# Second attention's last set and the output projection by query tile, with its head and its row transfers reordered

### What does this kernel compute?

```python
x = x + _L0_attn_ref(_layernorm(x), ...)       # 32 heads of 16, 16 key/value heads, causal, with biases
x = x + _L0_ffn_ref(_layernorm(x), ...)        # NF4-quantised gated MLP, 512 -> 1376 -> 512
x = x + _L1_attn_ref(_layernorm(x), Wq, Wk, Wv, Wo)
x = x + _L1_ffn_ref(_layernorm(x), ...)        # block-scaled gated MLP, 512 -> 1792 -> 512

def _L1_attn_ref(x, Wq, Wk, Wv, Wo):           # 32 query heads of 16, 8 key/value heads
    q, k, v = heads(x @ Wq), heads(x @ Wk), heads(x @ Wv)
    q, k = _rope(q), _rope(k)
    scores = einsum('bkgqd,bkmd->bkgqm', qg, k) / np.sqrt(HEAD_DIM)
    attn = softmax(where(causal, scores, -inf))
    out = einsum('bkgqm,bkmd->bkgqd', attn, v).reshape(b, s, HIDDEN)
    return out @ Wo

def linear_dsv3(x, wq, w_scale):               # three of these, silu(g) * u between them
    xq, xs = act_quant(x)                      # absolute maximum of each token and 128 columns
    return (xq * xs) @ dequant(wq, w_scale).T
```

### What was edited?

Five things are altered. (1) The two f16 rows of the maxima go in two transfers instead of four, each to both halves of the stacked queries (both attentions). (2) TensorE's wait for `entered` in the first attention moves behind the first projections; these wait for the layer norm's low parts and, for the first one, for each piece of the weights (`weights` of `PrepareNF4` does nothing in the second attention). (3) In the second attention the third and fourth query projections, their evacuation, rotation and stacking move behind the first maxima's split and rows; one step of loads moves with them. (4) The last set of the second attention is written out by itself: its eight probability steps alternate between two pairs of banks in the order `ORDER`, values are weighed, turned back and normalised for each of the two query tiles, and the output projection is done by tile (`transpose(3)` and `transpose(4)` are the last set's rows of tile 0 and 1). (5) The scaled weights' scaling and splitting is redistributed over the sets, with the last unit's low parts behind the attention, and the front of the final network is cut into `sums` and `normalise`, the one of tile 0 within the attention; its waits for all weights become waits for single ones, and its PSUM banks are renamed.

```diff
-                N_ROWS = 16 * MROWS * 2
+                N_ROWS = 16 * MROWS
                 N_INIT = 2 * NKG + 2
                 LAST = NG - 1
                 K_BY_ACT, K_BY_DVE = (0, 1), (2, 3)
                 SUB = HH * NCH
                 AT_OUT, AT_BACK = 2 * NCH, 3 * NCH - 1 - (1 if NCH == 3 else 0)
...
-                AT_QUERY = (NCH + 2, SUB - 2) if NCH == 3 else (2, 4)
+                AT_QUERY = {(-1, NCH + 2): 2, (-1, SUB - 2): 3} if NCH == 3 else {(-1, SUB - 1): 2, (0, 3): 3}
+                FIRST_SPLIT = AT_BACK if NCH == 3 else AT_BACK - 1
...
+                TILED = NCH == 2
+                ORDER = [(0, 0), (0, 1), (1, 0), (1, 1), (2, 0), (3, 0), (2, 1), (3, 1)]
                 turns = [("S", 0, hh, t) for hh in range(HH) for t in range(NCH)]
-                for s in range(NG):
+                for s in range(NG - 1 if TILED else NG):
                     for hh in range(HH):
                         for t in range(NCH):
                             turns += ([("S", s + 1, hh, t)] if s < LAST else []) + [("T", s, hh, t)]
+                if TILED:
+                    turns += [("T", LAST, *at) for at in ORDER]
                 pair_of = {step: 2 if step[:2] == ("T", LAST) else n % 3 for n, step in enumerate(turns)}
+                if TILED:
+                    for n, at in enumerate(ORDER):
+                        pair_of["T", LAST, *at] = 1 + n % 2
...
-                uses += [("q", 2), ("q", 3), ("tm", 0, 0)]
-                for s in range(NG + 1):
+                uses += [("q", 2), ("q", 3), ("tm", 0, 0)] if NCH == 3 else [("tm", 0, 0), ("q", 2)]
+                for s in range(LAST if TILED else NG + 1):
                     uses += [("tm", s, 1)] if s < NG else []
+                    uses += [("q", 3)] if s == 0 and NCH == 2 else []
                     uses += [("back", s - 1, 0), ("av", s - 1, 1)] if s else []
                     uses += [("tm", s + 1, 0)] if s + 1 < NG else []
                     uses += [("back", s - 1, 1)] if s else []
                     uses += [("av", s, 0)] if s < NG else []
+                if TILED:
+                    uses += [("tm", LAST, 1), ("back", LAST - 1, 0), ("av", LAST - 1, 1), ("wt", 0), ("back", LAST - 1, 1),
+                             ("wt", 1), ("wt", 2), ("av", LAST, 0), ("back", LAST, 0), ("av", LAST, 1), ("wt", 3),
+                             ("back", LAST, 1), ("wt", 4), ("in", 0)]
...
-                        for f in range(2):
-                            for k in range(MROWS):
-                                at = 64 * f + ROWS + k
-                                sp.dma_start(Qst[g ][at:at + 1, 2 * u:2 * u + 2, :].rearrange("k h (q n) -> k (h q) n", n=P),
-                                             msp[f * 2 * NQ:(f + 1) * 2 * NQ, u, k, :]).then_inc(s_rows[u], 16)
+                        for k in range(MROWS):
+                            sp.dma_start(Qst[g][ROWS + k:64 + ROWS + k + 1:64, 2 * u:2 * u + 2, :].rearrange("f h (q n) -> f (h q) n", n=P),
+                                         msp[:, u, k, :]).then_inc(s_rows[u], 16)
...
-                        if s < 0:
+                        if s < 0 and NCH == 3:
                             stack(sp, 2, 0)
                             stack(sp, 2, 1)
                         if s >= 0:
                             rows(s, 1)
+                        if s == 0 and NCH == 2:
+                            stack(sp, 2, 0)
+                            stack(sp, 2, 1)
                         if s + 1 < NG:
                             rows(s + 1, 0)
-                        if s < 0:
+                        if s == (0 if NCH == 2 else -1):
                             stack(sp, 3, 0)
                             stack(sp, 3, 1)
-                        side.sync(sp, s)
+                        if s == 0 and NCH == 2:
+                            side.sync(sp, -1)
+                        if s >= 0 or NCH == 3:
+                            side.sync(sp, s)
...
+                    def last_exp(n):
+                        exp(LAST, n, *ORDER[n])
+                    def evacuate(i):
+                        side.projection.evacuate(act, i, x_of["wt", i])
...
+                    if TILED:
+                        last_exp(0)
+                        last_exp(1)
+                        side.w.high(act, 10, 0)
+                        last_exp(2)
+                        out_t(LAST - 1, 1)
+                        last_exp(3)
+                        evacuate(0)
+                        side.w.high(act, 10, 1)
+                        evacuate(1)
+                        last_exp(4)
+                        last_exp(5)
+                        last_exp(6)
+                        evacuate(2)
+                        out_t(LAST, 0)
+                        last_exp(7)
+                        side.w.high(act, 11, 0)
+                        evacuate(3)
+                        side.w.high(act, 11, 1)
+                        out_t(LAST, 1)
+                        evacuate(4)
...
+                    def norm_tile(tile):
+                        reach(dve, s_tr, 2 * LAST + tile + 1)
+                        link = Chain(dve, s_norm, past(s_norm) + 3 * (2 * LAST + tile))
+                        t = x_of["back", LAST, tile][:, 0:TQ].rearrange("p (x c) -> p x c", c=32)
+                        link(dve.reciprocal(rl[:, tile, :], t[:, :, HD]))
+                        for f in range(2):
+                            at = LAST * P + f * HH * HD
+                            link(dve.tensor_tensor(ao[:, tile, at:at + HH * HD].rearrange("p (w e c) -> p w e c", w=2, c=HD),
+                                                   t[:, :, 0:HD].rearrange("p (w f e) c -> p w f e c", f=2, e=2)[:, :, f, :, :],
+                                                   rl[:, tile, :].rearrange("p (w f e) -> p w f e", f=2, e=2)[:, :, f, :].unsqueeze(3).to_broadcast([P, 2, 2, HD]),
+                                                   ALU.mult), False)
...
-                                if n == AT_BACK and s + 1 < NG:
+                                if n == (FIRST_SPLIT if s < 0 else AT_BACK) and s + 1 < NG:
...
+                    if TILED:
+                        split_max(LAST, 1)
+                        norm(LAST - 1, 0)
+                        side.w.low(dve, 10, 0)
+                        norm(LAST - 1, 1)
+                        side.w.low(dve, 10, 1)
+                        norm_tile(0)
+                        side.front.sums(dve, 0)
+                        norm_tile(1)
+                        side.front.normalise(dve, 0)
...
-                    entered(pe)
+                    side.begin(pe)
...
+                            side.weights(pe, g, part, k)
...
+                    def weigh_tile(tile):
+                        to = enter(("av", LAST, tile))
+                        reach(pe, s_exp, LAST * SUB + (6, 8)[tile])
+                        kts = [kt for kt in range(QT) if QSTEP * kt < (tile + 1) * P]
+                        for w in range(2):
+                            for kt in kts:
+                                lo, hi = max(QSTEP * kt, tile * P), (tile + 1) * P
+                                for f in range(2):
+                                    for e in range(2):
+                                        at = 32 * (2 * f + e)
+                                        last = pe.matmul(to[at:at + 32, w * P + lo - tile * P:(w + 1) * P],
+                                                         V[:, LAST % NKG, kt, kv_of(LAST, f, 2 * w + e), :],
+                                                         PT[2 * w + e][:, f, pt_at[kt] + lo - QSTEP * kt:pt_at[kt] + hi - QSTEP * kt],
+                                                         start=(kt == 0), stop=(kt == kts[-1]))
+                                if w == 1 and kt == kts[-1]:
+                                    last.then_inc(s_av, 1)
+                                yield
...
-                        q = itertools.chain(project(2, 0), project(3, 0))
+                        q = itertools.chain(project(2, 0), project(3, 0) if NCH == 3 else ())
                         for n in range(SUB):
-                            do(q, 3 if NCH == 3 else 6)
+                            if NCH == 3 or n > AT_BACK:
+                                do(q, 3 if NCH == 3 else 6)
...
+                        elif NCH == 2:
+                            late = project(3, 0)
+                            do(late, 6)
...
+                    entered(pe)
...
+                    if TILED:
+                        last_scores_t(0)
+                        max_t(LAST, 1)
+                        last_scores_t(1)
+                        back(LAST - 1, 0)
+                        late = weigh(LAST - 1, 1)
+                        do(late, 1)
+                        last_scores_t(2)
+                        do(late)
+                        last_scores_t(3)
+                        transpose(0)
+                        back(LAST - 1, 1)
```

(157 more changed lines are left out.)

104 lines of the change are left out of this document (60 added, 44 removed).

### What does the profiler show before the change?

How to read it: one execution, slowest core, us unless ns; L and a number is a source line. 1 busy time by engine, 2 the same in 40 slices (tenths; PEclk the granted TensorE clock), 3 DMA queues, 4 the chain that set the end, 5 groups by cost and what they waited for, 6 DMA issues and landing times.

```text
span 548.8 us, 11202 instructions; the slowest of 8 cores (541.0 to 549.1 us)
## 1 busy us (share of the span) xinstructions
PE 444.9 (81%) x4604; PEld 223.0 (41%) x4604; DVE 410.3 (75%) x752; ACT 280.3 (51%) x359; POOL 127.4 (23%) x168
## 2 busy tenths in 40 slices
PE   3596678878678899999999999995648778589997
PEld 2252233333343444444444444454325444235553
DVE  6339788978798878898889973784698994357555
ACT  3243444654458766877668772443656556121110
POOL 3501222648320000000000000606099840000000
PEclk9999578978968899999999999999757778969999
DMA  8933100003101101110110202865122210000000
GB/s 219 287 93 89 30 2 2 3 2 43 44 1 41 40 3 39 41 40 6 38 39 3 59 1 66 257 221 177 46 97 79 90 67 3 0 0 1 2 19 19
DMA packets 29154, 31.69 MB, mean 58 GB/s; under 512 B 12848, under 2 KB 18608, under 8 KB 28848
## 3 DMA queue, kind: packets, MB, share of 16 engines
q1 hardware_dynamic: 28240, 30.40, 19.2%
q10 hardware_dynamic: 864, 0.59, 0.5%
HBM read 26.63 MB, written 0.52 MB: 49 GB/s over the span
## 4 chain that ended last, share of the span: by engine, by line
PE 46%; DVE 31%; issue 7%; SPq 5%; ACT 4%; DMA 4%; POOL 1%; ACTq 1%; DVEq 0%; POOLq 0%
PE turn L1520 11%; PE score L2016 7%; PE turn L892 6%; DVE nf_compared L1198 5%; DVE a_Mx L707 4%; PE score L1231 4%; PE turn L823 3%; PE score L876 3%; DVE nf_am L1104 2%; SPq L533 2%; PE score L862 2%; PE score L2035 2%; DMA select<-in_own_rows 2%; PE score L1236 2%; PE score L848 1%
## 5 line engine op out<-in xcount | busy, mean ns | idle before, releaser
L1208 ACT ACTIVATE nf_compared<-nf_vn,nf_offset 128x1536 f16<-128x1536 f32 x70 | 107.1, 1569 | 1.8 <-DVE ao L766 1.6
L680 ACT ACTIVATE a_PT<-score 128x1024 f32<-128x1024 f32 (+2 forms) x80 | 64.6, 811 | 76.4 <-PE score L876 48.7
L707 DVE TENSOR_REDUCE a_Mx<-score 128x2 f32<-128x256 f32 (+2 forms) x96 | 79.4, 859 | 18.3 <-PE score L848 17.9
L1231 PE MATMUL score<-nf_compared,nf_diag 64*64 64x512 f16 x800 | 73.6, 394 | 12.5 <-DVE nf_compared L1198 8.5
L1198 DVE TENSOR_SCALAR nf_compared<-nf_vn 128x1536 f16<-128x1536 f32 x80 | 75.9, 949 | 0.0
L876 PE MATMUL score<-a_Qst,a_Kst 50*128 50x128 f16 (+5 forms) x256 | 33.5, 306 | 37.7 <-DVE a_Mx L707 17.3
L1236 PE MATMUL score<-nf_compared,nf_diag 64*64 64x256 f16 x800 | 57.4, 274 | 0.0
L1788 POOL TENSOR_TENSOR nf_compared<-nf_compared,arena 128x256 f32<-128x256 f32 (+1 forms) x10 | 8.5, 875 | 192.0 <-DMA nf_compared<-in_w 192.0
L1231 PEld LDWEIGHTS score<-nf_compared,nf_diag 64*64 64x64 f16 x800 | 24.1, 108 | 49.3 <-issue 25.5
L862 PE MATMUL score<-a_Kst,a_Qst 48*128 48x128 f16 (+2 forms) x192 | 34.3, 364 | 11.0 <-DMA a_Qst<-a_qs 5.6
L592 POOL TENSOR_SCALAR_AFFINE_SELECT a_PT<-a_PT 128x256 f32<-128x256 f32 x64 | 30.9, 500 | 52.4 <-ACT a_PT L680 52.0
(11 more groups left out here) (245 smaller groups left out, 1037.8 us busy)
## 6 DMA issues: line engine op xcount, KB each, us to landing
nf_raw<-in_w SPq DMA_DIRECT2D x22, 256.0 KB, 4.0
dq_unit<-in_w SPq DMA_DIRECT2D x5, 1024.0 KB, 12.4
arena<-in_w SPq DMA_DIRECT2D x1, 2816.0 KB, 19.2
w_raw<-in_wqkv SPq DMA_DIRECT2D x4, 512.0 KB, 10.7
xres<-in_w SPq DMA_DIRECT2D x2, 1024.0 KB, 6.0
ao<-in_w SPq DMA_DIRECT2D x2, 1024.0 KB, 8.2
nf_vn<-in_wqkv SPq DMA_DIRECT2D x4, 384.0 KB, 5.1
nf_compared<-in_w SPq DMA_DIRECT2D x3, 512.0 KB, 6.6
```

Of the source, the lines that this page charges most:

```text
L680: act.activation(PT[hh][:, :, chunk_at[c]:chunk_at[c] + chunk_n[c]], score[pair_of["T", s, hh, c]][:, :, 0:chunk_n[c]], ACT.Exp, scale=sca ...
L707: dve.tensor_reduce(Mx[:, u, :, e, qt], score[pair_of["S", g, hh, t]][:, :, s_at[qt]:s_at[qt] + KEYS * (qt + 1)], AX.X, ALU.max).then_inc( ...
L1208: act.activation(signs[made % len(signs)], unit.vn[i % 2][:, :], ACT.Sign, scale=SIGN_LINES[n][0], bias=self.offset[:, n:n + 1]).then_inc( ...
L1231: prod = pe.matmul(bank[a][64 * j:64 * j + 64, :], self.diag[half, first + part, :], mask[half, j * D:(j + 1) * D], **ends)
```

### How long did it take before?

| | |
|---|---|
| time, median of 3 runs | 560.74 us (552.47 to 562.64) |
| profiled execution, its own time | 551.8 us |
| span of its cores | 541.0 to 549.1 us |
| busy, core of the page | PE 81%, DVE 75%, ACT 51%, POOL 23% |
| first attention | about 19 to 150 us |
| first gated network | about 150 to 370 us |
| second attention and output projection | about 370 to 476 us |
| final network | about 476 to 549 us |

### Did it help?

Change in run time: -2.9%.

The kernel after takes 535.27 us (median of 4 runs, 534.72 to 536.5). The ratio to the kernel before is 0.9709, with a 95% interval of 0.969 to 0.9727: 16 us off about 552. In some executions, whatever the kernel, some of the cores are granted a lower clock and take some per cent longer, and the ratio leaves these executions out. The prediction was 537 us, 527 to 548, and the time lies near its middle. Its parts do not.

A forecast was written before the change was run, and what follows sets the result against it. The prediction saw no single limit, but waits on hand-overs along one chain. Its terms, 5.5 + 7 + 6 = 18.5 us off a profiled 551.8, gave about 533; 3 us and a little more were added: 537 us, range 527 to 548.

The forecast's parts named there:

- The tail: Last rows to the projection's sum by tile: about 17 us instead of 23.6; 5 us off, 1 us for row transfers.
- the two splits of weights on VectorE: Final network's front: two weight splits ahead of and between its steps, 1.2 us each, lose some of the gain.
- The head of the first attention: First projection starts at 14.9 and ends near 20.1 instead of 24.5: 4.5 us off, 1 us for row transfers.
- starting earlier by 4 us ends earlier by 4 us: First attention's head: the first projection's earlier start was counted as 4.5 us off.
- The rows term: First attention's head: four row transfers become two, 1 us off.
- The head of the second attention: Queries put behind the first rows, split at about 391 instead of after 397.02: 7 us of some 15 freed.
- a wait taken away here reaches the end: All three places lie on the chain of waits, so most of what is cut there should reach the end.
- The strongest way to the other side: Last set's fixed TensorE order, two bank pairs, fuller set 0 and lower clock eat all gain: about 563 us; slower 0.03.

### Why was the prediction right in its time and wrong in its parts?

The change made the kernel faster by 16 us, and the main cause is the last set of the second attention, worked by query tile with the projection and the final network's front inside it: with everything else of the change undone, this alone gave a ratio of 0.9772 (0.9721 to 0.9824) to the kernel before, some 12.6 of the 16 us. By stages it takes 10.6 us from the second attention and 1.4 from the final network behind it. The forecast, 537 us, came near the measured 535.27 because one term was too small and two were too large.

The tail was forecast at 5 us, and 1 for its row transfers. It was mis-sized, in the right direction. The forecast put 17 us between the last rows and the projection's sum of tile 0; the trace has 14.2, from 23.6 before. The sum comes earlier because tile 0 needs only six of the eight exponentials, and besides them one short weighting of 0.90 us, half of another and the products of tile 0 stand ahead of it, and because TensorE goes on with the other pair of banks while ScalarE takes the exponential: with all eight steps on one pair the stretch took 3.4 us more, the whole kernel about 2. How much of the rest is each of these was not measured. The forecast took off another microsecond for the two splits of weights on VectorE, and they cost next to nothing: one filled a hole, the other (1.22 us, to 463.12) ran while TensorE and ScalarE prepared the front's input (to 463.00), and the steps from the sum to the first product took 7.7 us, before 8.1. Left out was the clock, as the forecast had the final network stay as it is. Before, TensorE waited 4.0 us at a stretch for VectorE in the front and the stretch around the first product was granted 0.66 of 2.4 GHz, so that the product took 7.52 us (the median of the cores is 6.95). Now TensorE is busy for 18.9 of 22 us ahead of it, and the product took 5.35 us at a granted 1.00 on every core; this difference covers the 1.4 us that the final network gained. The Trainium skill, TensorE: Matmul & The Clock Gate, "What's actually happening", says that the gate is set by how busy the array has been recently; the two traces agree.

The head of the first attention was forecast at 4.5 us for the early projection and 1 for the rows, and gave 3.0 at the first probability step (56.0 to 53.0), of which 2.5 are left where the second attention starts (369.2 to 366.7, medians of the eight cores). The failing step is "starting earlier by 4 us ends earlier by 4 us". The first projection did start 4.2 us earlier, but the first score step only 0.5 us. The chain after shows another path: mask constants at 19, GpSimd's four fills of the stacked keys of 1.81 us each until 27.1, two for the values until 28.3, then the stacking and its transfer. It lay just behind the old one and hadn't been on the chain before. With the early projection taken back, the first probability step came 1.1 us later; with the stacking made independent of the later fills, 2.1 us earlier. The rows term was a little low: the two transfers instead of four gave 1.4 to 1.9 us there, between kernels that ran on different chips.

The head of the second attention was forecast at 7 us of some 15. That step is wrong, and it starts from a misread row. The forecast let the probabilities of the stage's first set, set 0, begin at 413.8, after a row transfer of 4.72 us. They began at 402.33; what came at 413.86 was the fifth of the set's eight steps, which waited for the set's second rows. The first probability step does come 5.2 us earlier relative to the first score, but from there to the final network the work then takes about 2 us more, and with the old order put back the kernel took 0.9691 (0.9653 to 0.9729) of the kernel before, no more than the full change. In sum of both stretches the new order is 1.5 us better, within what two executions differ by. The step that failed is that a wait taken away here reaches the end. As the rows suggest, though no run isolates it, a wait taken away ahead of a stage that is bound by one engine's work is only worth the idle time that this engine had there. VectorE was busy for 7 to 8 of each 10 us between 385 and 415 us before, and the query's rotations and splits came back in set 0, where VectorE is now busy for 9.9 of 10 us (400 to 410 us, slowest core). Set 0 took 15.1 us from its first to its eighth probability step before, 17.5 with the change, and 15.9 with the old order put back.

The 6 us transfer that the change newly made, rows of the second set (set 1) behind 2 MB of weights, looks like the reason for the loss and mostly isn't. With seven eighths of these two loads left out the wait was gone, and from the seventh probability step of set 0 to that of set 2 it took 33.2 us in the median of the cores, against 33.1 with the wait; VectorE's maxima and weight splits stand on the chain there. Only where the wait was longest did it cost something: the slowest core, whose transfer took 7.49 us, needed 35.5 us. The kernel with the small loads took 533.79 us, 1.5 less than the full change, with intervals that touch.

The strongest way to the other side, that fixed order and two pairs of banks would eat the gain, did not come: TensorE's other work fell between the steps, and it was busy for 18.9 of the last 22 us ahead of the final network.

### What carries over to other kernels?

A last stage that has no successor to overlap with is worth cutting by output tile: the first tile's chain into the next stage then runs beside the second tile's work, and TensorE stays busy, which here came with a granted clock of 1.00 in place of 0.66 at the start of the next stage. Before counting an earlier start in full, look for the second path into the same step (here fills by GpSimd that ended at 28.3 us, with no row on the old chain). In a stage whose pace is set by one engine, price a changed order by that engine's idle time, and don't take a long wait of another engine on the new chain for a cost until it has been taken away once: here cores idle for up to 4.5 us in it lost nothing, one idle for 5.61 lost about 2 us. Before counting what a delayed transfer holds, look which steps wait for it.

### What did the runs show of the hardware?

- The granted clock of a wholly busy TensorE was not always the same. In the final network it was 1.00 on all eight cores of the kernel after, which took 62.6 us for it; with the early projection taken back, in an execution on another chip, it had a mean of 0.81, between the levels of 1.2 and 2.4 GHz, on all eight, and the stage took 73.3 us. With the tail alone changed, cores 0 and 1 had 0.81 and about 73 us while cores 2 to 7, in the same execution, had 1.00 and 62.6. So the chip alone doesn't decide it, and what does was not measured.
- A transfer of rows landed 1.6 us after its issue where the transfer engines had little to do (1.59 us for 1 KB before, with the engines busy for 0.01 of the time around it; 1.61 us for 2 KB after, with 0.14), but 6.02 us after it on core 6 and 7.49 on core 0 behind two loads of 1 MB. The Trainium skill, DMA: Bandwidth & Descriptors, "Anatomy of one DMA — SWDGE (gpsimd) path", puts a transfer's fixed part at about 2.0 us, for transfers that GpSimd issues; these come from SyncE, and the traces' 1.6 us are of that size.
- A transfer of stacked queries took 4.46 us to land in the kernel after, issued at 32.67, and 8.10 us with the fills' wait loosened, issued at 27.56, nearer to the large loads of the start (the page after shows the transfer engines busy for 8, 9 and 6 tenths in its first three slices of 13.4 us). That these loads are the cause was not tested.
